# A gated recurrence on one core: the update gate's products, twelve against eight with a sum on VectorE

## The chip, the cores and the metric

One core of a Trainium2 chip runs the whole program. The metric is the device time of one execution in microseconds (us), the median of several runs. Engines are named as in the profile: PE (TensorE matrix products), PEld (its weight loads), DVE (VectorE), ACT (ScalarE), POOL (GpSimd), SP (the queue that issues most DMAs).

## The reference

The input x has 2 sequences of 1024 tokens with 256 features, and cond has one row of 256 for each sequence. A layer with four gated experts and one shared branch (256 to 1024 to 256, tanh-gelu between) is added to x. Over its result runs a recurrence along the tokens, and what it gives is added again:

```python
z = sigmoid(xz[t] + h @ U_z + vz)
r = sigmoid(xr[t] + h @ U_r + vr)
hh = tanh(xh[t] + r * h @ U + vh)
h = (1.0 - z) * h + z * hh        # out[t] = h
```

Here xz, xr and xh are the layer's output times W_z, W_r and W, and vz, vr and vh come from cond. The 1024 steps depend on each other, and each needs three products of the state h (2 rows of 256) with a 256 x 256 matrix.

## The kernel before, in words

**Layout.** Features lie on the 128 partitions, in KC = 2 halves; a step's state for both sequences is 4 numbers on each partition. The tokens are cut into CH = 16 chunks of CT = 64. For each gate one PSUM bank (r_ps, z_ps, c_ps) holds the pre-activations of two chunks; DVE seeds them with the bias (`seed`, L556), and the input's share (xz, xr, xh) is added by the products of `project`.

**Split state.** A product in 32 bits is replaced by three in 16 bits. U is split into u_high and u_mid (fp16), the state into a high half, which is read as the upper 16 bits of the 32-bit number (`h_bits`, bf16), and a low half `h_low` (fp16). HIGH_PRODUCTS are the high half with u_high and u_mid, 2 x 2 blocks each, so 8 products; LOW_PRODUCTS are the low half with u_high, 4 products. Each gate so has 12 products a step, issued by `recur`. A product needs 2 columns only; the moving operand is widened to 20 (H_FILL) or 40 (FILL) columns with zeros that follow the state, so the array has something to stream, and only the last of a sum is 2 columns wide.

**One step on PE** (loop over s, t = s mod 64), written out in this order: 8 high and 4 low products of R (the reset gate), 12 of Z (the update gate), `side(c, t, 0)`, then 8 high and 4 low products of C (the candidate), `side(c, t, 1)`. R's high products wait for the new state (part_ready, H_HIGH), its low ones for `h_low` (H_LOW), C's high ones for `p_cur` (P_HIGH), C's low ones for `p_low` (P_LOW). Between the two, `side` works off a list (SIDE): one unit in window 0, two in window 1, of the next chunk's layer (`up` L699, `down` L717, `project` L733, each in 32 bits). Where a window has no unit, `idle` (L649) streams 256 columns in window 0 and 384 in window 1. In window 1 of t = 1, 17, 33 and 49, one unit is a TURN: two transposes (L739) of the last 16 steps' output into `rows_ps`, a part of the bank z_tanh_ps; they wait until both blends of this step are done (semaphore blended).

**One step on ACT**: tanh of R, of Z, of C (`gate_tanh`, L395), each as soon as PE has counted up preact; then, where due, a gelu of the side work (L389), and once in 16 steps a copy of output rows.

**One step on DVE**, in this order: p_cur = (tanh_r + 1) * h (L610); p_low, its low half (L613); two blends that need tanh_z (L618, L620); side work (seeds, residuals); the scan that makes the new h from tanh_c and the blends (L626); h_low (L629); half_h (L630); the output column out_feat (L635); side work. So the chain of a step is R's products, tanh, p_cur, C's products, tanh, scan.

Of the kernel before, what the change touches and what calls it, by code (L numbers as in the profile page):

```python
# [7 lines left out]
ALU = mybir.AluOpType  # L8
ACT = mybir.ActivationFunctionType
AX = mybir.AxisListType  # L10
# [27 lines left out]
def moe_gru_kernel(nc, x, cond, gate_w, gate_b, time_w, time_b, ew1, eb1, ew2, eb2, sw1, sb1, sw2, sb2,  # L38
# [86 lines left out]
    with ctx:  # L125
        def sb(name, shape, dt=F32):
            return ctx.enter_context(nc.sbuf_tensor(name, shape, dt))
# [57 lines left out]


        h_cur = sb("h_cur", [P, H_FILL // B, 2 * ST])
        h_low = sb("h_low", [P, H_FILL // B, ST], F16)
        p_cur = sb("p_cur", [P, KC, FILL])
        p_low = sb("p_low", [P, KC, FILL], F16)  # L190
        blend = sb("blend", [P, 2 * ST])
# [64 lines left out]
        seeded = sem("seeded")  # L256

        preact = sem("preact")
        act_done = sem("act_done")
        part_ready = sem("part_ready")  # L260
        blended = sem("blended")
# [3 lines left out]
        out_written = [sem(f"out_written{i}") for i in range(2)]  # L265


        PARTS_STEP = 4
        P_HIGH, P_LOW, H_HIGH, H_LOW = 1, 2, 3, 4

        BLEND_STEP = 3
        block = ctx.enter_context(nc.Block())
# [78 lines left out]
        def _(act):  # L351
# [39 lines left out]

            def gate_tanh(s, g):
                c, t = divmod(s, CT)
                act.wait_ge(preact, s * GATES + g + 1)
                act.activation((tanh_r, tanh_z, c_now)[g].rearrange("p (m b) -> p m b", b=B),  # L395
                               gate_v[g][:, c % 2, :, t, :], ACT.Tanh, scale=0.5 / GAIN).then_inc(act_done, 1)

            def copy_rows(n):
                act.wait_ge(turned, n + 1)
# [28 lines left out]
        def _(dve):  # L428
# [9 lines left out]
            dve.memset(nothing[:, :], 0.0)  # L438
            dve.memset(p_cur[:, :, :], 0.0)
            dve.memset(p_low[:, :, :], 0.0)  # L440
            dve.memset(h_low[:, :, :], 0.0)
            dve.memset(h_cur[:, :, :], 0.0).then_inc(part_ready, PARTS_STEP)
            dve.memset(blend[:, :], 0.0)
            link(dve.memset(picked[:, :], 1.0))
# [159 lines left out]
            for s in range(T):  # L604
                c, t = divmod(s, CT)
                parts = s * PARTS_STEP

                dve.wait_ge(act_done, s * GATES + R + 1)
                dve.wait_ge(part_ready, parts + H_HIGH)
                dve.scalar_tensor_tensor(p_cur[:, :, 0:B], sq(tanh_r), 1.0, sq(h_now), ALU.add, ALU.mult  # L610
                                         ).then_inc(part_ready, 1)
                dve.wait_ge(part_ready, parts + PARTS_STEP + P_HIGH)
                dve.tensor_tensor(p_low[:, :, 0:B], p_cur[:, :, 0:B], p_bits[:, :, 1:2 * B:2], ALU.subtract  # L613
                                  ).then_inc(part_ready, 1)

                dve.wait_ge(act_done, s * GATES + Z + 1)
                dve.wait_ge(blended, (s + 1) * BLEND_STEP)
                dve.scalar_tensor_tensor(blend_v[:, :, 0], tanh_z, 1.0, half_s[:, :], ALU.add, ALU.mult  # L618
                                         ).then_inc(blended, 1)
                dve.scalar_tensor_tensor(blend_v[:, :, 1], tanh_z, 1.0, half_h[:, :], ALU.subtract, ALU.mult  # L620
                                         ).then_inc(blended, 1)
                side(c, t, 1)

                dve.wait_ge(act_done, s * GATES + C + 1)
                dve.wait_ge(blended, (s + 1) * BLEND_STEP + 2)
                dve.tensor_tensor_scan(h_cur[:, 0, :], cand, blend[:, :], 0.0, ALU.mult, ALU.add  # L626
                                       ).then_inc(part_ready, 1)
                dve.wait_ge(part_ready, parts + PARTS_STEP + H_HIGH)
                dve.tensor_tensor(h_low[:, 0, :], h_now, h_high, ALU.subtract).then_inc(part_ready, 1)  # L629
                dve.tensor_scalar(half_h[:, :], h_now, -0.5, None, ALU.mult).then_inc(blended, 1)  # L630

                body, row = divmod(s, STEPS)
                if row == 0 and body >= 2:
                    dve.wait_ge(turned, body - 1)
                last = dve.scalar_tensor_tensor(  # L635
                    out_feat[:, body % 2, :, row * B:(row + 1) * B], sq(h_now), h_unscale[:, :],
                    feat[:, :, s * B:(s + 1) * B], ALU.mult, ALU.add)
                if row == STEPS - 1:
                    last.then_inc(body_added, 1)

                if t < CT - 1:
                    side(c, t + 1, 0)

        @block.tensor
        def _(pe):
# [144 lines left out]
            pe.wait_ge(u_split, GATES)  # L790

            HIGH_PRODUCTS = [(m, k, w) for m in range(KC) for k in range(KC) for w in (u_high, u_mid)]
            LOW_PRODUCTS = [(m, k, u_high) for m in range(KC) for k in range(KC)]

            def load(g, product):
# [10 lines left out]
            def recur(s, g, low, product, last_of_sum=False, loaded=False):  # L806
# [11 lines left out]
                if loaded:  # L818
# [2 lines left out]
                return mm(gate_ps[g][:, at:at + width], w[:, g, k, m * P:(m + 1) * P], moving, start=False,  # L821
                          stop=last_of_sum, skip_group_check=True)

            def side(c, t, window):
                for what, *of in SIDE[t, window]:
                    if what == TURN:
# [11 lines left out]
                    elif c < CH - 1:  # L838
# [7 lines left out]
                        else:  # L846
# [3 lines left out]
                                pe.wait_ge(seeded, (c + 2) * GATES * KC)  # L850
                            if g == Z and k == 0:

                                pe.wait_ge(act_done, (c * CT + t) * GATES + Z + 1)
                            project(c + 1, g, m, k)

                real = 0 if c == CH - 1 else sum(what != TURN for what, *_ in SIDE[t, window])
# [5 lines left out]
            for s in range(T):  # L862
# [10 lines left out]
                for product in LOW_PRODUCTS[1:]:  # L873
                    last = recur(s, R, True, product, product is LOW_PRODUCTS[-1])
                last.then_inc(preact, 1)
                for product in HIGH_PRODUCTS:
                    recur(s, Z, False, product)
                for product in LOW_PRODUCTS:
                    last = recur(s, Z, True, product, product is LOW_PRODUCTS[-1])
                last.then_inc(preact, 1)  # L880
                side(c, t, 0)
                load(C, HIGH_PRODUCTS[0])
# [41 lines left out]
```

## Time and profile before

| what | value |
|---|---|
| three runs | 1901.71, 1903.41 (median), 1906.19 us |
| the profiled execution: its time, its span | 1902.25 us, 1900.5 us |
| PE, PEld busy | 1876.4 us (99%), 1728.7 us (91%) |
| DVE, ACT, POOL busy | 1191.2 us (63%), 693.7 us (37%), 199.6 us (11%) |
| starts of R's first product (L800), first and last step | 54.2 and 1894.4 us |
| granted TensorE clock, mean | 0.998 |

The span is from the first to the last recorded instruction; what lies around it (1.75 us) belongs to the execution's own time. The loop over the 1024 steps takes 1840 us of the span. A product's recorded duration holds its way through the array: products that start 0.025 us apart are each recorded with 0.16 to 0.18 us, so the busy share of PE is near 100% wherever the next one starts before the last one's record ends, and says little on whether PE could have started earlier. What a step waits for is read from the starts in the timeline.

### The profile page before, as it was taken

The page shows a single profiled execution, that of the slowest core. Times are in us where ns is not written, and L with a number is a line of the kernel's source. Part 1 is how long each engine was busy: PE and PEld are TensorE (multiplying, and loading weights), DVE is VectorE, ACT ScalarE, POOL GpSimd, SP SyncE. Part 2 cuts the span into 40 slices and gives each one's busy share as a digit, 9 for nine tenths or more (in the row PEclk, how much of TensorE's full clock was granted, in tenths as well). Part 3 has the DMA queues.
Part 4 walks back from the last instruction along what each step waited for, and adds up shares of the span by engine and source line. Part 5 has one row for each costly group of instructions (what it writes and reads, how often), then busy time and mean ns, then how long its engine had stood idle before and what let it go on. Part 6 is the DMA issues. An engine that isn't in the chain of part 4 may idle for free.

```text
span 1900.5 us, 102803 instructions
## 1 busy us (share of the span) xinstructions
PE 1876.4 (99%) x42993; PEld 1728.7 (91%) x42994; DVE 1191.2 (63%) x8422; ACT 693.7 (37%) x3785; POOL 199.6 (11%) x515
## 2 busy tenths in 40 slices
PE   8999999999999999999999999999999999999998
PEld 8999999999999999999999999999999999999766
DVE  5566666666666666666666666665666666666555
ACT  4333333333333333333333333333333333333222
POOL 0110101101020110101101011010101101011000
PEclk9999999999999999999999999999999999999999
DMA  8000000000000000000000000000000000000000
GB/s 317 3 4 5 5 4 5 5 4 5 5 5 5 4 5 5 4 5 5 4 5 5 4 5 5 4 5 5 4 5 4 5 5 4 5 5 4 5 5 4
DMA packets 16910, 23.69 MB, mean 12 GB/s; under 512 B 3584, under 2 KB 15159, under 8 KB 16444
## 3 DMA queue, kind: packets, MB, share of 16 engines
q1 hardware_dynamic: 15280, 17.05, 2.6%
q8 instruction: 336, 5.51, 1.2%
q14 instruction: 130, 1.06, 0.2%
q10 hardware_dynamic: 1164, 0.07, 0.0%
HBM read 15.01 MB, written 2.10 MB: 9 GB/s over the span
## 4 chain that ended last, share of the span: by engine, by line
PE 96%; DVE 1%; ACT 1%; issue 1%; DMA 0%; SPq 0%; DVEq 0%
PE up_ps L699 19%; PE y_ps L717 19%; PE z_ps L821 16%; PE r_ps L821 13%; PE c_ps L821 13%; PE r_ps L800 6%; PE c_ps L800 3%; DVE h_cur L626 1%; PE up_ps L649 1%; ACT rc_tanh_ps L395 1%; PE c_ps L733 1%; PE z_tanh_ps L739 1%; PE r_ps L733 1%; PE z_ps L733 1%; PE y_ps L728 1%
## 5 line engine op out<-in xcount | busy, mean ns | idle before, releaser
L699 PE MATMUL up_ps<-feat,up_w 128*128 128x128 f32 x2528 | 517.8, 302 | 0.0
L717 PE MATMUL y_ps<-hidden,down_w 128*128 128x128 f32 x2528 | 513.4, 300 | 0.0
L797 PEld LDWEIGHTS <-u_high 128*128 128x128 f16 x4096 | 399.3, 97 | 8.2
L626 DVE TENSOR_TENSOR_SCAN h_cur<-rc_tanh_ps,blend 128x8 f32<-128x8 f32 x1024 | 177.4, 173 | 364.5 <-ACT rc_tanh_ps L395 363.0
L395 ACT ACTIVATE rc_tanh_ps<-r_ps 128x4 f32<-128x4 f32 x1024 | 161.8, 158 | 574.8 <-PE r_ps L821 574.7
L699 PEld LDWEIGHTS up_ps<-feat,up_w 128*128 128x128 f32 x2528 | 362.5, 190 | 1.0 <-ACT hidden L389 0.6
L717 PEld LDWEIGHTS y_ps<-hidden,down_w 128*128 128x128 f32 x2528 | 361.2, 190 | 0.4
L821 PEld LDWEIGHTS r_ps<-h_cur,u_mid 128*128 128x128 f16 x4096 | 252.3, 96 | 118.1 <-issue 51.9
L821 PE MATMUL r_ps<-h_cur,u_mid 128*128 128x20 bf16 (+5 forms) x4096 | 338.1, 179 | 0.0
L821 PE MATMUL z_ps<-h_cur,u_mid 128*128 128x20 bf16 (+5 forms) x4096 | 337.6, 179 | 0.0
L821 PE MATMUL z_ps<-h_cur,u_high 128*128 128x20 bf16 (+5 forms) x4096 | 336.5, 178 | 0.0
L821 PE MATMUL c_ps<-p_cur,u_mid 128*128 128x40 bf16 (+10 forms) x4096 | 336.0, 179 | 0.0
L395 ACT ACTIVATE rc_tanh_ps<-c_ps 128x4 f32<-128x4 f32 x1024 | 161.8, 158 | 457.7 <-PE c_ps L821 457.7
L610 DVE SCALAR_TENSOR_TENSOR p_cur<-rc_tanh_ps,h_cur 128x4 f32<-128x4 f32 x1024 | 166.9, 163 | 242.6 <-ACT rc_tanh_ps L395 216.5
L280 POOL TENSOR_TENSOR hidden<-hidden,expert_w 128x128 f32<-128x128 f32 (+3 forms) x416 | 164.2, 395 | 1358.3 <-ACT hidden L389 1358.3
L635 DVE SCALAR_TENSOR_TENSOR out_feat<-h_cur,h_unscale,feat 128x4 f32<-128x4 f32 x1024 | 296.7, 290 | 0.0
L821 PE MATMUL c_ps<-p_cur,u_high 128*128 128x40 bf16 (+6 forms) x3072 | 285.4, 179 | 0.0
L821 PE MATMUL r_ps<-h_cur,u_high 128*128 128x20 bf16 (+3 forms) x3072 | 285.3, 178 | 0.0
L821 PEld LDWEIGHTS c_ps<-p_cur,u_mid 128*128 128x128 f16 x4096 | 255.0, 96 | 31.0 <-issue 20.3
L821 PEld LDWEIGHTS z_ps<-h_cur,u_mid 128*128 128x128 f16 x4096 | 251.7, 96 | 0.0
L821 PEld LDWEIGHTS z_ps<-h_cur,u_high 128*128 128x128 f16 x4096 | 251.7, 96 | 0.0
L821 PE MATMUL z_ps<-h_low,u_high 128*128 128x20 f16 (+1 forms) x4096 | 243.7, 169 | 0.0
(145 smaller groups left out, 3742.6 us busy)
## 6 DMA issues: line engine op xcount, KB each, us to landing
up_w<-in_L_cond_ew SPq DMA_DIRECT2D x4, 1024.0 KB, 9.5
down_w<-in_L_cond_ew SPq DMA_DIRECT2D x4, 1024.0 KB, 10.4
x_rows<-in_x SPq DMA_DIRECT2D x8, 256.0 KB, 4.9
out<-out_rows SPq DMA_DIRECT2D x128, 16.0 KB, 1.8
up_w<-in_L_cond_sw SPq DMA_DIRECT2D x1, 1024.0 KB, 12.3
down_w<-in_L_cond_sw SPq DMA_DIRECT2D x1, 1024.0 KB, 13.1
cf<-in_L_cond_C_r SPq DMA_DIRECT2D x1, 256.0 KB, 9.3
cf<-in_L_cond_C_z SPq DMA_DIRECT2D x1, 256.0 KB, 9.5
```

The lines of the kernel that those rows point to most:

```text
L280: ins = engine.tensor_tensor(cols, cols, w, ALU.mult)
L395: act.activation((tanh_r, tanh_z, c_now)[g].rearrange("p (m b) -> p m b", b=B), gate_v[g][:, c % 2, :, t, :], ACT.Tanh, scale=0.5 / GAIN). ...
L610: dve.scalar_tensor_tensor(p_cur[:, :, 0:B], sq(tanh_r), 1.0, sq(h_now), ALU.add, ALU.mult).then_inc(part_ready, 1)
L626: dve.tensor_tensor_scan(h_cur[:, 0, :], cand, blend[:, :], 0.0, ALU.mult, ALU.add).then_inc(part_ready, 1)
L635: last = dve.scalar_tensor_tensor(out_feat[:, body % 2, :, row * B:(row + 1) * B], sq(h_now), h_unscale[:, :], feat[:, :, s * B:(s + 1) * ...
L649: mm(up_ps[bank][:, IDLE_AT:IDLE_AT + columns], ident16[:, :], keep_warm[:, 0:columns], start=start, stop=True, skip_group_check=True)
L699: last = mm(up_ps[n % 2][:, 0:COLS], up_w[:, e, k, j * P:(j + 1) * P], feat[:, k, c * COLS:(c + 1) * COLS], start=(k == 0), stop=(k == KC ...
L717: last = mm(y_ps[:, m * COLS:(m + 1) * COLS], down_w[:, e, j, m * P:(m + 1) * P], hidden[:, n % TILES_HELD, :], start=False, stop=(m == KC ...
L733: mm(gate_ps[g][:, at:at + COLS], wx[:, g, k, m * P:(m + 1) * P], feat[:, k, c * COLS:(c + 1) * COLS], start=False, stop=False, skip_group ...
L797: pe.ldweights(w[:, g, k, m * P:(m + 1) * P])
L800: return pe.add_instruction(mybir.InstMatmult(name=nc.get_next_instruction_name(), engine=mybir.EngineType.PE, ins=[pe.lower_ap(moving), p ...
L821: return mm(gate_ps[g][:, at:at + width], w[:, g, k, m * P:(m + 1) * P], moving, start=False, stop=last_of_sum, skip_group_check=True)
```

## The change

The state's high half is also written as fp16, `h_high16`, beside `h_low` in one buffer `h_two` of 11 pairs of columns (high, low, and zeros). Z's products are then: 4 of the high half with u_mid (MID_PRODUCTS), into the step's own column t as before; and 4 with u_high (`recur_two`), whose moving operand begins with both halves, so that the high half's product is added into column t - 1 and the low half's into column t. VectorE adds the two columns (`z_sum`), from which ScalarE takes the tanh, and then clears column t, which the next step uses as its second column. At t = 0 there is no column before it, and the 12 products stay.

```diff
+        h_two = sb("h_two", [P, 1 + H_FILL // B, ST], F16)
+        z_sum = sb("z_sum", [P, ST])
+        h_high16, h_low = h_two[:, 0, :], h_two[:, 1:, :]
...
-        PARTS_STEP = 4
-        P_HIGH, P_LOW, H_HIGH, H_LOW = 1, 2, 3, 4
+        PARTS_STEP = 6
+        P_HIGH, P_LOW, Z_CLEAR, H_HIGH, H_LOW, H_HIGH16 = 1, 2, 3, 4, 5, 6
...
-                act.wait_ge(preact, s * GATES + g + 1)
-                act.activation((tanh_r, tanh_z, c_now)[g].rearrange("p (m b) -> p m b", b=B),
-                               gate_v[g][:, c % 2, :, t, :], ACT.Tanh, scale=0.5 / GAIN).then_inc(act_done, 1)
+                if g == Z:
+                    act.wait_ge(z_summed, s + 1)
+                    before_tanh = z_sum[:, :].rearrange("p (m b) -> p m b", b=B)
+                else:
+                    act.wait_ge(preact, s * GATES + g + 1)
+                    before_tanh = gate_v[g][:, c % 2, :, t, :]
+                act.activation((tanh_r, tanh_z, c_now)[g].rearrange("p (m b) -> p m b", b=B), before_tanh,
+                               ACT.Tanh, scale=0.5 / GAIN).then_inc(act_done, 1)
...
+                dve.wait_ge(preact, s * GATES + Z + 1)
+                here = gate_v[Z][:, c % 2, :, :, :]
+                if t == 0:
+                    dve.tensor_copy(sq(z_sum[:, :]), here[:, :, 0, :]).then_inc(z_summed, 1)
+                else:
+                    dve.tensor_reduce(sq(z_sum[:, :]), here[:, :, t - 1:t + 1, :].rearrange("p m t b -> p m b t"),
+                                      AX.X, ALU.add).then_inc(z_summed, 1)
                 dve.wait_ge(part_ready, parts + PARTS_STEP + P_HIGH)
                 dve.tensor_tensor(p_low[:, :, 0:B], p_cur[:, :, 0:B], p_bits[:, :, 1:2 * B:2], ALU.subtract
                                   ).then_inc(part_ready, 1)
+                dve.wait_ge(z_summed, s + 1)
+                dve.memset(here[:, :, t, :], 0.0).then_inc(part_ready, 1)
...
                 dve.tensor_tensor(h_low[:, 0, :], h_now, h_high, ALU.subtract).then_inc(part_ready, 1)
+                dve.tensor_copy(h_high16, h_high).then_inc(part_ready, 1)
                 dve.tensor_scalar(half_h[:, :], h_now, -0.5, None, ALU.mult).then_inc(blended, 1)
...
+            MID_PRODUCTS = [(m, k, u_mid) for m in range(KC) for k in range(KC)]
...
+            def recur_two(s, product, last_of_sum):
+
+                m, k, w = product
+                c, t = divmod(s, CT)
+                at = (c % 2) * REGION + m * COLS + (t - 1) * B
+                width = 2 * B if last_of_sum else min(H_FILL, RANK - at)
+                return mm(gate_ps[Z][:, at:at + width], w[:, Z, k, m * P:(m + 1) * P],
+                          h_two[:, 0:width // B, k * B:(k + 1) * B], start=False, stop=last_of_sum,
+                          skip_group_check=True)
...
-                                pe.wait_ge(act_done, (c * CT + t) * GATES + Z + 1)
+                                pe.wait_ge(part_ready, (c * CT + t + 1) * PARTS_STEP + Z_CLEAR)
...
-                for product in HIGH_PRODUCTS:
+                for product in MID_PRODUCTS:
                     recur(s, Z, False, product)
-                for product in LOW_PRODUCTS:
-                    last = recur(s, Z, True, product, product is LOW_PRODUCTS[-1])
+                if t == 0:
+                    for product in LOW_PRODUCTS:
+                        recur(s, Z, False, product)
+                    for product in LOW_PRODUCTS:
+                        last = recur(s, Z, True, product, product is LOW_PRODUCTS[-1])
+                else:
+                    pe.wait_ge(part_ready, parts + H_HIGH16)
+                    for product in LOW_PRODUCTS:
+                        last = recur_two(s, product, product is LOW_PRODUCTS[-1])
                 last.then_inc(preact, 1)
```

On PE, in a step of the middle of a chunk, this stood between R's last product and C's first before. Of the eight rows of Z's high products, alternating between u_high and u_mid, the last three are shown:

```order
L821 MATMUL z_ps<-h_cur,u_mid 128x20
L821 MATMUL z_ps<-h_cur,u_high 128x20
L821 MATMUL z_ps<-h_cur,u_mid 128x20
L821 MATMUL z_ps<-h_low,u_high 128x20 x3
L821 MATMUL z_ps<-h_low,u_high 128x2
L699 MATMUL up_ps<-feat,up_w 128x128 [waits gelu_done]
L797 LDWEIGHTS u_high
L800 MATMUL c_ps<-p_cur,u_high 128x40 [waits part_ready]
```

And with the change, from R's last product on:

```order
L841 MATMUL r_ps<-h_two,u_high 128x2
L841 MATMUL z_ps<-h_cur,u_mid 128x20 x4
L850 MATMUL z_ps<-h_two,u_high 128x20 [waits part_ready]
L850 MATMUL z_ps<-h_two,u_high 128x20 x2
L850 MATMUL z_ps<-h_two,u_high 128x4
L736 MATMUL y_ps<-hidden,down_w 128x128
L817 LDWEIGHTS u_high
L820 MATMUL c_ps<-p_cur,u_high 128x40 [waits part_ready]
```

Four products of Z are gone, and the fifth of the eight that are left has a new wait on DVE.

On DVE a step's row of work was this before, from p_cur to out_feat (the scan stands here as the SCALAR_TENSOR_TENSOR that writes h_cur):

```order
L610 SCALAR_TENSOR_TENSOR p_cur<-rc_tanh_ps,h_cur 128x2x2 [waits part_ready,act_done]
L613 TENSOR_TENSOR p_low<-p_cur 128x2x2 [waits part_ready]
L618 SCALAR_TENSOR_TENSOR blend<-z_tanh_ps,half_s 128x4 [waits blended,act_done]
L620 SCALAR_TENSOR_TENSOR blend<-z_tanh_ps,half_h 128x4
L626 SCALAR_TENSOR_TENSOR h_cur<-rc_tanh_ps,blend 128x8 [waits blended,act_done]
L629 TENSOR_TENSOR h_low<-h_cur 128x4 [waits part_ready]
L630 TENSOR_SCALAR half_h<-h_cur 128x4
L635 SCALAR_TENSOR_TENSOR out_feat<-h_cur,h_unscale,feat 128x2x2
```

With the change it is this:

```order
L618 SCALAR_TENSOR_TENSOR p_cur<-rc_tanh_ps,h_cur 128x2x2 [waits part_ready,act_done]
L626 TENSOR_REDUCE z_sum<-z_ps 128x4 [waits preact]
L629 TENSOR_TENSOR p_low<-p_cur 128x2x2 [waits part_ready]
L632 MEMSET z_ps 128x2x2 [waits z_summed]
L636 SCALAR_TENSOR_TENSOR blend<-z_tanh_ps,half_s 128x4 [waits blended,act_done]
L638 SCALAR_TENSOR_TENSOR blend<-z_tanh_ps,half_h 128x4
L644 SCALAR_TENSOR_TENSOR h_cur<-rc_tanh_ps,blend 128x8 [waits blended,act_done]
L647 TENSOR_TENSOR h_two<-h_cur 128x4 [waits part_ready]
L648 CAST h_two<-h_cur 128x4
L649 TENSOR_SCALAR half_h<-h_cur 128x4
L654 SCALAR_TENSOR_TENSOR out_feat<-h_cur,h_unscale,feat 128x2x2
```

z_sum has come in between p_cur and p_low, the clearing between p_low and the blends, and the fp16 copy between h_low and half_h. On ACT the order is the same; the tanh of Z waits for z_sum in place of PE.

## Rows read from the trace of the kernel before

**Rows 1.** The page: the chain that ended last, its shares by engine.

```profile
PE 96%; DVE 1%; ACT 1%; issue 1%; DMA 0%; SPq 0%; DVEq 0%
```

**Rows 2.** Groups of instructions by form: count, then busy us, mean ns, idle.

```profile
L649 PE MATMUL up_ps<-keep_warm,ident 128*128 128x256 bf16 x109 | 29.5, 271 | 0.0
```

**Rows 3.** Timeline of one step with side work: start us, us, engine and instruction.

```profile
1109.15 0.18 PE L800 MATMUL r_ps<-h_cur,u_high 128*128 128x20 bf16 x1
...
1109.21 0.16 DVE L630 TENSOR_SCALAR half_h<-h_cur 128x4 f32<-128x4 f32 x1
...
1109.45 0.18 PE L821 MATMUL z_ps<-h_cur,u_high 128*128 128x20 bf16 x1
...
1109.65 0.24 PE L821 MATMUL z_ps<-h_low,u_high 128*128 128x20 f16 x4
1109.75 0.47 PE L717 MATMUL y_ps<-hidden,down_w 128*128 128x128 f32 x2
1109.81 0.16 DVE L610 SCALAR_TENSOR_TENSOR p_cur<-rc_tanh_ps,h_cur 128x4 f32<-128x4 f32 x1 [0.15 <-ACT rc_tanh_ps L395]
1109.92 0.16 ACT L395 ACTIVATE z_tanh_ps<-z_ps 128x4 f32<-128x4 f32 x1
1110.01 0.17 DVE L613 TENSOR_TENSOR p_low<-p_cur 128x4 f16<-128x4 f32 x1
1110.05 0.18 PE L800 MATMUL c_ps<-p_cur,u_high 128*128 128x40 bf16 x1
...
1110.11 0.16 DVE L618 SCALAR_TENSOR_TENSOR blend<-z_tanh_ps,half_s 128x4 f32<-128x4 f32 x1
...
1110.19 0.15 DVE L620 SCALAR_TENSOR_TENSOR blend<-z_tanh_ps,half_h 128x4 f32<-128x4 f32 x1
...
1110.26 0.18 PE L800 MATMUL c_ps<-p_low,u_high 128*128 128x40 f16 x1
...
1110.72 0.17 DVE L626 TENSOR_TENSOR_SCAN h_cur<-rc_tanh_ps,blend 128x8 f32<-128x8 f32 x1 [0.38 <-ACT rc_tanh_ps L395]
```

**Rows 4.** Timeline of one step of the last chunk, which has no side work.

```profile
1807.27 0.18 PE L800 MATMUL r_ps<-h_cur,u_high 128*128 128x20 bf16 x1 [0.18 <-DVE h_cur L626]
...
1807.87 0.27 PE L649 MATMUL up_ps<-keep_warm,ident 128*128 128x256 bf16 x1
1807.93 0.16 DVE L610 SCALAR_TENSOR_TENSOR p_cur<-rc_tanh_ps,h_cur 128x4 f32<-128x4 f32 x1 [0.32 <-ACT rc_tanh_ps L395]
...
1808.15 0.18 PE L800 MATMUL c_ps<-p_cur,u_high 128*128 128x40 bf16 x1
```

**Rows 5.** Timeline of PE: R's first product, 23 and 21 steps later.

```profile
1150.55 0.18 PE L800 MATMUL r_ps<-h_cur,u_high 128*128 128x20 bf16 x1
...
1844.55 0.18 PE L800 MATMUL r_ps<-h_cur,u_high 128*128 128x20 bf16 x1
```

**Rows 6.** Timeline of a step with a TURN, from the second blend on.

```profile
1122.79 0.15 DVE L620 SCALAR_TENSOR_TENSOR blend<-z_tanh_ps,half_h 128x4 f32<-128x4 f32 x1
...
1123.00 0.39 PE L739 MATMUL z_tanh_ps<-ident,out_feat 128*32 128x128 f32 x2
...
1123.34 0.10 PEld L797 LDWEIGHTS <-u_high 128*128 128x128 f16 x1
...
1123.55 0.18 PE L800 MATMUL r_ps<-h_cur,u_high 128*128 128x20 bf16 x1
```

**Rows 7.** Timeline of DVE in the setup: reduces and what comes behind one.

```profile
11.56 0.87 DVE L462 TENSOR_REDUCE seg_part<-feat 128x4 f32<-128x684 f32 x1 [0.87 <-ACT feat L375]
12.35 0.15 DVE L458 SCALAR_TENSOR_TENSOR cond_silu<-cond_tanh,small_cols 128x4 f32<-128x4 f32 x1
...
15.79 0.16 DVE L469 TENSOR_REDUCE seg_part<-seg_part 128x4 f32<-128x12 f32 x1
```

**Rows 8.** Groups by form: the seeds of C on DVE.

```profile
L556 DVE COPY c_ps<-gate_bias 128x128 f32<-128x128 f32 x32 | 9.0, 284 | 0.0
```

**Rows 9.** Windows: busy of PE, PEld, DVE, ACT, POOL, granted clock, DMA, GB/s.

```profile
1790.00:1890.00 100.00, 93.47 (x2200) 67.22 (x2197) 58.52 (x451) 27.69 (x173) 0.00 (x0) 1.00 0.02 4
```

More of the change, by code:

```diff
@@ L187, in moe_gru_kernel @@
         h_cur = sb("h_cur", [P, H_FILL // B, 2 * ST])
-        h_low = sb("h_low", [P, H_FILL // B, ST], F16)
+        h_two = sb("h_two", [P, 1 + H_FILL // B, ST], F16)
+        z_sum = sb("z_sum", [P, ST])
+        h_high16, h_low = h_two[:, 0, :], h_two[:, 1:, :]
         p_cur = sb("p_cur", [P, KC, FILL])
@@ L258, in moe_gru_kernel @@
         preact = sem("preact")
+        z_summed = sem("z_summed")
         act_done = sem("act_done")
@@ L440, in _ @@
             dve.memset(p_low[:, :, :], 0.0)
-            dve.memset(h_low[:, :, :], 0.0)
+            dve.memset(h_two[:, :, :], 0.0)
             dve.memset(h_cur[:, :, :], 0.0).then_inc(part_ready, PARTS_STEP)
```

## The prediction

> **What bounds the kernel now.** The chain that ended last comes first. It is put down to PE with 96% [rows 1], which would make every product that is taken away count. But it follows recorded durations, and a product's record is longer than its claim on the array, so the second view is the timeline of one step, read by starts.
>
> In a step with side work [rows 3], R's first product starts at 1109.15. Z's twelve run from 1109.45 to 1109.75: 0.30 us, 0.025 each. At 1109.75 follows the side unit, two products of 32 bits, and at 1110.05 C's first product. On the other side, p_cur starts at 1109.81 and takes 0.16, so its data are there at 1109.97. C starts 0.08 after that. In the last chunk, where window 0 holds a short idle product only [rows 4], p_cur ends at 1808.09 and C starts at 1808.15, 0.06 later; the one idle product began at 1807.87, and where two of the side unit take 0.30, it was through long before. So 0.06 is the way from DVE to PE, and in the full step PE is late by some 0.02: the side unit behind Z ends just after p_cur could have been used. From R's start to C's start it is 0.90 in the full step and 0.88 in the last chunk.
>
> How much this is over a step is read more finely from many: from 1109.15 [rows 3] to 1150.55 [rows 5] there are 23 steps, 1.800 us each; from 1807.27 [rows 4] to 1844.55 [rows 5] there are 21, 1.775 each. The last chunk computes the same recurrence with R, Z and C as long as before, but its PE has time to spare. Its 1.775 is the chain R, tanh, p_cur, C, tanh, scan and back alone. So the products of Z are in the way by 0.025 us a step, not by their 0.30.
>
> **The change part by part.**
>
> *Four products fewer.* PE is through with Z 4 x 0.025 = 0.10 earlier. What was late by 0.025 is then early, and p_cur sets C's start. The gain in such a step is 0.025, and 0.075 of the 0.10 turns into waiting. How many steps are full: the idle product of 256 columns stands 109 times [rows 2], 64 of them in the last chunk, so 45 in the other 15 chunks (3 each). Of 960 steps 915 have a unit in window 0. The 15 with t = 0 keep twelve products, which leaves 900: 900 x 0.025 = 22.5 us. The two step lengths are good to a few ns, so 0.022 to 0.027, or 19.8 to 24.3 us.
>
> *The new wait of PE.* h_high16 goes where half_h now starts, 0.06 after R's first product [rows 3]; with 0.16 and 0.06 of way it is there at 0.28, and the product that waits comes at 0.40 (twelve of R, four of Z). It costs nothing as long as this 0.12 lasts.
>
> *z_sum ahead of p_low.* This is the place to look at, as C's low products need p_low. p_low starts at 1110.01, ends at 1110.18 and with 0.06 of way is usable at 1110.24; its product started at 1110.26 and would now be due at about 1110.235. So p_low has no time left to give. z_sum waits for Z's sum: now tanh_z starts 0.20 after Z's last product, at 1109.92 [rows 3]; with the last product 0.10 earlier the sum is there at about 1109.82. By then p_cur is just being issued at 1109.81. The second blend starts 0.08 after the first, which takes 0.16 [rows 3]: independent work overlaps on DVE. So z_sum starts at about 1109.89. p_low waits for p_cur's data until 1110.01 anyhow. z_sum delays it only if it holds DVE for over 0.12. No reduce from PSUM stands in the trace. The nearest rows are reduces in the setup: one takes 0.87, and the next instruction starts 0.79 after it, 0.08 before its end; a small one takes 0.16 [rows 7]. So a small one should hold DVE for 0.08; the other end is the whole 0.16 and the 0.03 or 0.04 until p_low starts behind p_cur (p_cur ends at 1109.97), 0.19 to 0.20. I take 0.08, and nothing is lost.
>
> The Trainium skill speaks against this: VectorE: DVE Perf Modes, section The DRAIN you can't avoid, says that the next operation cannot issue until the pipeline of the one before has emptied. The blends and the reduce above do not agree with it, as each is followed before its end. By it z_sum would start at p_cur's end and p_low at z_sum's; what that costs is the third rival below.
>
> *tanh_z, the clearing, the blends.* z_sum ends at 1110.05; with 0.04 of way and 0.16, tanh_z ends at 1110.25, against 1110.08 now. The clearing lies before the first blend and has 0.2 us for itself. The blends move by 0.17 to 1110.28 and 1110.36, and the second ends at 1110.51. The scan needs them at 1110.70 (1110.72 now [rows 3], C being 0.025 earlier). Cover 0.19: nothing.
>
> *The turning steps lose it.* A TURN waits for the second blend, since its transposes write the bank that tanh_z lies in. Now the blend ends at 1122.94 and the transposes start at 1123.00; the last of the two transposes and two side products behind it starts at 1123.34, with R's next weights loading beside it. That is 0.11 from one to the next, so PE is free at 1123.45, and R comes at 1123.55 [rows 6]: 0.10 to spare. Moved by 0.17, PE is free at 1123.62, while R would be due at 1123.525. Such a step lengthens by about 0.095. There are 4 in each of 15 full chunks but for the very first, 59: 5.6 us. Bounds: 0, if the transposes close up, and 0.195 each, 11.5 us, if none of the spare can be used. In the last chunk an idle product follows, and the spare nearly covers it.
>
> *The fp16 copy on DVE* moves half_h and out_feat by 0.08. p_cur finds DVE free in a plain step (0.15 idle before it [rows 3]), so 0.07 is left. Behind out_feat lie C's seeds, 30 in the loop, 0.28 each [rows 8]; there p_cur can come up to 0.08 later: 0 to 2.4 us, I take 1.
>
> **Sum.** -22.5 + 5.6 + 1 = -15.9. The profiled execution took 1902.25 us, of which the span is 1900.5; the changed one should take 1886.4. The median of the runs is 1.2 above the profiled one, so **1887.5 us**, with its own range from 1903.4 - 24.3 = 1879 to 1903.4 - 19.8 + 11.5 + 2.4 = 1898.
>
> **The rivals.**
>
> *No gain left* (0.07). PE stalls at the new wait before Z's fifth product by the 0.075 that is spare or more, or the side unit is late for another reason, and C starts where it does now. For: no weight load that waits for DVE stands among 20-column products now. Against: p_low's wait is met in time and delays nothing. The full step stays at 1.800, the turning steps lose 0.07 each (0.17 less 0.10), 4.1 us, and the seeds 1: 1908.5, slower by 0.27%.
>
> *z_sum holds p_low back* (0.05), the one clearly on the other side. If z_sum holds DVE from 1109.89 for 0.19, p_low starts 0.07 later, and C's low products, tanh, scan and the next step with it: 1.845 a full step, +0.045 x 900 = 40.5; 0.07 in the other 123 steps is 8.6; the turning steps add some 2: 1954.5. It decides from a hold of 0.12, and from 0.145 the step is longer than now. For: no small independent reduce is recorded. Against: rows 3 and rows 7. A hold from 0.12 to 0.145 (a further 0.06) gives 1887 to 1913.
>
> *Every instruction of DVE waits for the end of the one before* (0.02). z_sum then starts at 1109.97, p_low at 1110.13, 0.12 late; full steps take 1.895: 900 x 0.095 + 123 x 0.12 = 100, or 2003 us. The overlapping blends speak against it. It is what the page named above would do here.
>
> *Each product counts in full* (0.02), as the chain's 96% reads: 900 x 0.10 = 90 less, 1813. Against: in rows 4 PE has nothing to do and C still waits for p_cur.
>
> *PE's clock falls* (0.01), as it idles 0.08 more a step. Against: in the last chunk PE waits for p_cur as it would here, PEld is busy 67%, and the granted clock stayed at 1.00, its 2.4 GHz [rows 9]. If it did fall, the products' 0.025 would double: over 2000.
>
> That the change does less than it says is excluded by the order of instructions: eight products in all but 16 of the 1024 steps.
>
> **How the numbers follow.** The forecast has 0.77. Its range, and half of the cases between, take it to 1900; 1879 to 1900 holds about 8 in 10. A measurement of this kernel can tell about 0.2% (3.8 us) from no change. Faster by that: the forecast, half of the cases between and the full count, 0.82. Within it: the other half of the cases between, 0.03. Slower: no gain (just beyond 0.2%), the two on DVE, the clock, 0.15.
>
> **What would show it.** In the profile after, full steps take 1.775, and C's first product starts 0.06 after p_cur's end in all of them. z_sum starts 0.08 after p_cur, p_low 0.20 after it as now. tanh_z starts 0.17 later in the step. The transposes start some 0.17 later against R, and steps with a TURN last about 1.87. The prediction is wrong if p_low moves, if C's start does not, or if the granted clock leaves 1.00.

## The result and the profile after

The median after is **1899.91 us** (19 runs, 1896.91 to 1906.23) against 1903.15 (19 runs of before on the same chips): a ratio of 0.9978 with the 95% interval [0.9969, 0.9988]. The kernel is faster, as forecast, but by 0.22% where the forecast said 0.84%: 3.2 us in place of 15.9. The profiled execution after took 1901.32 us, its span 1899.4, its mean granted clock was 0.991. Two runs of the experiments below lie far above the others of their kernel, one of kernel 1 (2591.42 us) and one of kernel 4 (2180.48 us, at a granted clock of 0.556), and are left out there.

The step does what the prediction said. The timeline of one step with side work, of the kernel after (start us, us, engine and instruction), beside [rows 3]:

```profile
1109.53 0.18 PE L820 MATMUL r_ps<-h_cur,u_high 128*128 128x20 bf16 x1
...
1109.59 0.16 DVE L648 CAST h_two<-h_cur 128x4 f16<-128x4 bf16 x1
...
1109.83 0.25 PE L841 MATMUL z_ps<-h_cur,u_mid 128*128 128x20 bf16 x4
...
1109.93 0.24 PE L850 MATMUL z_ps<-h_two,u_high 128*128 128x20 f16 x4
...
1110.03 0.47 PE L736 MATMUL y_ps<-hidden,down_w 128*128 128x128 f32 x2
1110.19 0.16 DVE L618 SCALAR_TENSOR_TENSOR p_cur<-rc_tanh_ps,h_cur 128x4 f32<-128x4 f32 x1
...
1110.27 0.15 DVE L626 TENSOR_REDUCE z_sum<-z_ps 128x4 f32<-128x8 f32 x1
1110.39 0.17 DVE L629 TENSOR_TENSOR p_low<-p_cur 128x4 f16<-128x4 f32 x1
1110.41 0.18 PE L820 MATMUL c_ps<-p_cur,u_high 128*128 128x40 bf16 x1
...
1110.46 0.18 ACT L403 ACTIVATE z_tanh_ps<-z_sum 128x4 f32<-128x4 f32 x1 [0.30 <-DVE z_sum L626]
...
1110.67 0.16 DVE L636 SCALAR_TENSOR_TENSOR blend<-z_tanh_ps,half_s 128x4 f32<-128x4 f32 x1
...
1110.75 0.15 DVE L638 SCALAR_TENSOR_TENSOR blend<-z_tanh_ps,half_h 128x4 f32<-128x4 f32 x1
...
1111.07 0.17 DVE L644 TENSOR_TENSOR_SCAN h_cur<-rc_tanh_ps,blend 128x8 f32<-128x8 f32 x1 [0.17 <-ACT rc_tanh_ps L403]
...
1111.30 0.18 PE L820 MATMUL r_ps<-h_cur,u_high 128*128 128x20 bf16 x1
```

Z's eight products start 0.20 before the side unit, not 0.30. C starts 0.06 after p_cur's end (1110.35), the step takes 1.775. z_sum starts 0.08 after p_cur and takes 0.15, p_low starts 0.20 after p_cur as before. What moved is the end of the DVE work: the second blend starts 0.32 before the scan, where it was 0.53 in [rows 3]. This stretch between the start of the second blend and that of the scan is what the rest turns on.

Taken over all steps (starts of R's first product, 1023 differences), the loop takes 1839.3 us, before 1840.2. The forecast, 15.9 less, would be 1824.3. Against 1.7755 a step, the excess after is made of these:

| steps | count | excess, us |
|---|---|---|
| plain, and t = 0 | 880 | 1.2 |
| with a TURN | 61 | 6.1 |
| t = 26, behind a seed of C | 15 | 1.3 |
| late (0.03 to 0.32 longer than the others) | 52 | 9.2 |
| in or beside a stretch at the lower clock | 15 | 5.2 |

In before, the excess of 23.8 is the 0.025 of the full steps and 1.5 us of 25 late steps; no step of the loop lies at the lower clock in its profile. So two things stand between forecast and result: **late steps and the clock**.

A late step, the timeline of the kernel after at step 23:

```profile
96.18 0.16 DVE L636 SCALAR_TENSOR_TENSOR blend<-z_tanh_ps,half_s 128x4 f32<-128x4 f32 x1
...
96.26 0.15 DVE L638 SCALAR_TENSOR_TENSOR blend<-z_tanh_ps,half_h 128x4 f32<-128x4 f32 x1
96.39 0.16 ACT L403 ACTIVATE rc_tanh_ps<-c_ps 128x4 f32<-128x4 f32 x1 [0.24 <-PE c_ps L841]
...
96.86 0.17 DVE L644 TENSOR_TENSOR_SCAN h_cur<-rc_tanh_ps,blend 128x8 f32<-128x8 f32 x1 [0.46 <-ACT rc_tanh_ps L403]
...
97.09 0.18 PE L820 MATMUL r_ps<-h_cur,u_high 128*128 128x20 bf16 x1 [0.18 <-DVE h_cur L644]
```

The view names tanh of C as what the scan waited for, but that was done at 96.55, and the scan starts 0.31 after it, not 0.02 or 0.03 as at 1111.07 above. It starts 0.60 after the second blend began. The other kind, step 14 of the same kernel, has the second blend 0.27 behind the first in place of 0.08:

```profile
79.92 0.16 DVE L636 SCALAR_TENSOR_TENSOR blend<-z_tanh_ps,half_s 128x4 f32<-128x4 f32 x1
80.19 0.16 DVE L638 SCALAR_TENSOR_TENSOR blend<-z_tanh_ps,half_h 128x4 f32<-128x4 f32 x1
80.45 0.17 DVE L644 TENSOR_TENSOR_SCAN h_cur<-rc_tanh_ps,blend 128x8 f32<-128x8 f32 x1
```

Counted through the trace, these are not any instructions: outside the stretches at the lower clock, every late scan and late blend is a DVE instruction whose number leaves 63 when divided by 128 (its semaphore waits counted as instructions). One in 128 *may* start late; whether it costs something depends on where in the step it falls. After, it cost 0.28 as the scan (17 times), 0.12 as the second blend (16) and 0.12 as the fp16 copy (about half of 17), often with a little more in the next step; as p_cur, p_low, the clearing or out_feat nothing. A step has 14 DVE instructions now and had 11. The page's row of the queue that carries instructions (packets, MB, share), before and after:

```profile
q14 instruction: 130, 1.06, 0.2%
q14 instruction: 154, 1.26, 0.2%
```

The 24 more are the 3072 more DVE instructions divided by 128, so this queue seems to bring DVE's instructions in pieces of 128. The trace has the packets' own times too: one starts 0.65 to 0.95 us (median 0.67) behind the start of each of the 17 late scans, and 0.64 to 0.70 behind each of the 16 late second blends. So the late instruction did not wait for that packet, which comes behind it.

The clock, windows of the kernel after (us, busy of PE, PEld, DVE, ACT, POOL, granted clock, DMA, GB/s):

```profile
700.00:734.00 34.00, 33.56 (x725) 29.86 (x724) 25.56 (x213) 13.14 (x71) 1.60 (x4) 1.00 0.02 5
734.40:751.40 17.00, 17.00 (x278) 14.88 (x278) 9.51 (x82) 3.79 (x23) 0.37 (x1) 0.50 0.01 2
751.40:785.00 33.60, 33.49 (x718) 30.16 (x715) 26.78 (x208) 13.78 (x73) 5.23 (x14) 1.00 0.02 6
```

From 734.4 to 751.4 the granted clock is 0.50, PE's 1.2 GHz; R's first product comes at 740.01 and again at 742.56, a step of 2.55. A second stretch in the loop, from 283.8, lasts 3.4 us. Over the 19 runs the clock was 0.984 to 0.996, and the time rose by about 0.8 us for each 0.001 that it was lower.

The stretches start at like places. The one at 734.4 begins in step 58 of chunk 5, the one at 283.8 in the first step behind chunk 1, counted from 0. In the profiles of kernels 3, 4, 6 and 8 the clock falls eight more times in the first fifteen chunks, each time in the last six steps of an odd chunk or in the first step behind one. The kernel cuts a product's columns at the end of the gate's bank (`RANK - at`), and odd chunks lie in its second half. Just before the fall, half of R's eight high products have 12 columns in place of 20:

```profile
733.05 0.17 PE L841 MATMUL r_ps<-h_cur,u_high 128*128 128x12 bf16 x1
```

In the last chunk, which has no side work, it falls in the change at step 52 and in kernel 8 already at steps 5, 33 and 46. All columns of a step's products with u_high and u_mid add up to 808 in most steps and to 476 in the last step of an odd chunk; before the change these were 886 and 516. The runs of before are not free of it: of the 44 taken beside the experiments, four had a clock of 0.984 to 0.991 and took 1906.71 to 1915.08 us.

The TURN steps came as forecast, 0.100 each on average for 0.095. Beside [rows 6], after:

```profile
1123.18 0.15 DVE L638 SCALAR_TENSOR_TENSOR blend<-z_tanh_ps,half_h 128x4 f32<-128x4 f32 x1
...
1123.39 0.39 PE L758 MATMUL z_tanh_ps<-ident,out_feat 128*32 128x128 f32 x2
...
1123.84 0.18 PE L820 MATMUL r_ps<-h_cur,u_high 128*128 128x20 bf16 x1
```

The step began at 1121.96, so it took 1.88. The transposes start 0.21 after the second blend's start as before, and 1.43 into the step where it was 1.25.

### The profile page after: what moved, and what is told of

The parts are those of the page before. It is cut to its first block, busy times and chain, and to the rows that moved or that the text cites. A ratio compares the mean times of both kernels' runs of the same rounds, so it can differ in the third digit from the quotient of the medians.

```text
span 1899.4 us, 97811 instructions
## 1 busy us (share of the span) xinstructions
PE 1853.4 (98%) x38961; PEld 1633.5 (86%) x38962; DVE 1453.8 (77%) x11494; ACT 712.9 (38%) x3785; POOL 198.8 (10%) x515
## 4 chain that ended last, share of the span: by engine, by line
PE 89%; DVE 5%; ACT 3%; issue 2%; DMA 0%; SPq 0%; DVEq 0%
PE y_ps L736 18%; PE up_ps L718 18%; PE r_ps L841 13%; PE c_ps L841 12%; PE c_ps L820 6%; PE r_ps L820 6%; PE z_ps L841 5%; PE z_ps L850 4%; ACT rc_tanh_ps L403 3%; DVE h_cur L644 2%; DVE p_cur L618 1%; PE z_tanh_ps L758 1%; PE c_ps L752 1%; PE z_ps L752 1%; PE r_ps L752 1%
## 5 line engine op out<-in xcount | busy, mean ns | idle before, releaser
L403 ACT ACTIVATE z_tanh_ps<-z_sum 128x4 f32<-128x4 f32 x1024 | 181.6, 177 | 311.2 <-DVE z_sum L626 305.7
L649 DVE TENSOR_SCALAR half_h<-h_cur 128x4 f32<-128x4 f32 x1024 | 265.3, 259 | 0.0
L841 PE MATMUL z_ps<-h_cur,u_mid 128*128 128x20 bf16 (+5 forms) x4096 | 259.5, 178 | 0.0
L850 PE MATMUL z_ps<-h_two,u_high 128*128 128x20 f16 x4032 | 241.1, 169 | 0.2
L392 ACT ACTIVATE hidden<-up_ps,small_cols 128x128 f32<-128x128 f32 x632 | 231.1, 366 | 16.9 <-PE up_ps L718 15.6
L654 DVE SCALAR_TENSOR_TENSOR out_feat<-h_cur,h_unscale,feat 128x4 f32<-128x4 f32 x1024 | 222.7, 218 | 0.0
## 6 DMA issues: line engine op xcount, KB each, us to landing
down_w<-in_L_cond_ew SPq DMA_DIRECT2D x4, 1024.0 KB, 10.3
```

Of the source, the lines that this page charges most:

```text
L392: act.activation(hidden[:, n % TILES_HELD, :], up_ps[n % 2][:, 0:COLS], ACT.Gelu_apprx_tanh, bias=small_cols[:, at:at + 1]).then_inc(gelu_ ...
L654: last = dve.scalar_tensor_tensor(out_feat[:, body % 2, :, row * B:(row + 1) * B], sq(h_now), h_unscale[:, :], feat[:, :, s * B:(s + 1) * ...
L850: return mm(gate_ps[Z][:, at:at + width], w[:, Z, k, m * P:(m + 1) * P], h_two[:, 0:width // B, k * B:(k + 1) * B], start=False, stop=last ...
```

## The experiments

The theory was: the gain a full step is 0.025 as forecast; 6 us go to the TURN steps; and what is missing beyond that is the late DVE instruction, whose delay the later blends no longer cover, and the clock. Rivals: Z's four products give less than 0.025 a step; DVE's new work costs in plain steps; the late steps come from side units or transfers.

**1. The products alone.** The kernel before without Z's four products of the high half with u_high; this part of the product for z is left out.

```diff
-                for product in HIGH_PRODUCTS:
+                for product in HIGH_PRODUCTS[1::2]:
```

> The kernel before without Z's four products of the high half with u_high, so that part of z is left out; VectorE and ScalarE as before. Theory (the four products were in the way by 0.025 us in 900 steps, and other things took that back in the changed kernel): full steps 1.775, steps with a TURN as the others, time about 1903.2 - 22.5 = 1881, up to 1886 if the granted clock falls here too (to 0.99). Rival (the products were never worth that much): 1890 or more with full steps over 1.785.

Measured: 1888.45 us (five runs), ratio 0.9913 [0.9895, 0.993], clock 0.987 to 0.993. That lies between what the theory and the rival said. Its trace is not of one of these runs, so none of its steps is read here. The gain is 15 us, not 22, at a lower clock than before's (0.995 or more in 9 of 11 runs beside it), with none of DVE's new work in it. So the lower clock comes without VectorE's sum too.

**2. The same with the clock held.** As 1, and 40 columns in place of 20 for the products that stream from h_low; z again lacks that part.

```diff
-        h_low = sb("h_low", [P, H_FILL // B, ST], F16)
+        h_low = sb("h_low", [P, FILL // B, ST], F16)
...
-                width = B if last_of_sum else min(FILL if g == C else H_FILL, RANK - at)
+                width = B if last_of_sum else min(FILL if g == C or low else H_FILL, RANK - at)
```

> The kernel before the change without Z's four products of the high half with u_high (so a part of the product for z is left out, and VectorE does what it did before), and with 40 columns in place of 20 for the products that stream from h_low (R's and Z's four low ones). Theory: the 0.025 of 900 full steps are all that four products give, and what the kernel without them at 20 columns lacked of it (1889 at a clock of 0.987 to 0.993) is the clock; with the clock back at 0.996 to 0.998 it takes 1881 us (1879 to 1883). Rival (what it lacked is something else in the step): 1888 to 1890 at whatever clock, with plain steps over 1.778 in its profile.

Measured: 1879.82 us, ratio 0.9869 [0.9845, 0.9893], profile's clock 0.997. Its loop takes 1817.6 us, 22.55 less than before's 1840.16, beside the forecast's 22.5 (0.4 of it is of the steps with t = 0, which the change leaves as they are). It has 25 late steps at 0.07 each, as many as before has. So what kernel 1 lacked came back with the wider products and the clock.

**3. VectorE's part alone.** The changed kernel with twelve products for Z in every step, so with the sum and the clearing, but no product fewer.

```diff
-                if t == 0:
+                if True:
```

> The changed kernel with all twelve products of Z in every step; the sum, the clearing and the fp16 copy on VectorE stay. Theory: full steps stay at 1.800, p_low where it was, and the cost of the VectorE part shows alone: a TURN step longer by 0.10 to 0.13 (6 to 8 us) and one VectorE instruction in 128 that comes late, in places no longer covered, some 8 us more than before; granted clock 0.998; time 1915 to 1920. Rival (VectorE's work costs little and the loss is TensorE's clock): 1903 to 1908.

Measured: 1923.28 us, ratio 1.0099 [1.0084, 1.0115], clock 0.993 to 0.997. Its profile's loop is 20.2 us above before's, in terms: TURN steps 7.1, late steps 9.5, seeds 1, clock 2.5; full steps are at 1.800. VectorE's part so costs 20 us, none of it in plain steps. The clock falls here too, with all products, only less (two stretches, 10.2 us together); by about that much the time lies above what was expected.

**4. The TURN as second unit.** The changed kernel with the transposes behind the side products of their window, not ahead of them.

```diff
+    for slot in TURNS:
+        SIDE[slot].append(SIDE[slot].pop(0))
```

> The changed kernel with the TURN as the second unit of its window, behind the side unit, in place of the first. Theory: the transposes no longer wait with PE idle, steps with a TURN fall from 1.885 to about 1.78 to 1.80, 61 x 0.09 = 5.5 us less: 1894. Rival (the wait for the blend is hidden behind something else): 1898 to 1901.

Measured: 1894.00 us (five runs), ratio 0.9946 [0.9928, 0.9964], 5.9 below the change. The 61 TURN steps lose 0.5 us together. The timeline of one in this kernel:

```profile
1115.88 0.47 PE L721 MATMUL up_ps<-feat,up_w 128*128 128x128 f32 x2
1115.92 0.15 DVE L641 SCALAR_TENSOR_TENSOR blend<-z_tanh_ps,half_h 128x4 f32<-128x4 f32 x1
...
1116.18 0.38 PE L761 MATMUL z_tanh_ps<-ident,out_feat 128*32 128x128 f32 x2
...
1116.47 0.18 PE L823 MATMUL r_ps<-h_cur,u_high 128*128 128x20 bf16 x1
```

The side products now fill the time until the blends are done; the transposes come 0.26 after the second blend's start and no longer hold R up: the TURN steps of this kernel have a median of 1.778, in place of 1.884.

**5. 40 columns everywhere.** The changed kernel with H_FILL = 40, to give PE more to stream.

```diff
-H_FILL = 20
+H_FILL = 40
```

> The changed kernel with H_FILL 40 in place of 20: R's and Z's products stream as many columns as C's, which start 0.025 us apart as well. Theory (TensorE's clock falls in stretches because PE streams less): step lengths the same, granted clock back to 0.997 or 0.998, time 5 to 6 us less: 1894, and runs closer together. Rival (the clock falls whatever the columns): 0.991 and 1900; or the wider products start further apart than 0.025 and full steps get longer than 1.776.

Measured: 2007.94 us, ratio 1.0544 [1.0526, 1.0563]. The clock was 0.997 to 0.998 in every run, with none of the loop at 1.2 GHz, so this half is as the clock theory has it; but the steps take 1.89. The timeline says why:

```profile
1001.38 0.21 PE L841 MATMUL r_ps<-h_cur,u_mid 128*128 128x40 bf16 x1
1001.42 0.21 PE L841 MATMUL r_ps<-h_cur,u_high 128*128 128x40 bf16 x1
1001.46 0.21 PE L841 MATMUL r_ps<-h_cur,u_mid 128*128 128x40 bf16 x1
...
1001.63 0.18 PE L820 MATMUL r_ps<-h_two,u_high 128*128 128x40 f16 x1
1001.66 0.21 PE L841 MATMUL r_ps<-h_two,u_high 128*128 128x40 f16 x3
1001.73 0.30 PE L841 MATMUL z_ps<-h_cur,u_mid 128*128 128x40 bf16 x4
```

Products of 40 columns that read h_cur (every fourth 16-bit number) start 0.04 apart, not 0.025; three that read h_two (40, 30 and 2 columns) take from 1001.66 to 1001.73, still 0.025 each. As a test of the clock's price this kernel is spoilt; the next one widens only what is free.

**6. 40 columns from h_two only.**

```diff
-        h_two = sb("h_two", [P, 1 + H_FILL // B, ST], F16)
+        h_two = sb("h_two", [P, 1 + FILL // B, ST], F16)
...
-                width = B if last_of_sum else min(FILL if g == C else H_FILL, RANK - at)
+                width = B if last_of_sum else min(FILL if g == C or low else H_FILL, RANK - at)
...
-                width = 2 * B if last_of_sum else min(H_FILL, RANK - at)
+                width = 2 * B if last_of_sum else min(FILL, RANK - at)
```

> The changed kernel with 40 columns in place of 20 for the products that stream from h_two (R's four low ones and Z's four of the high half with the low one), the added columns being zeros; products from h_cur keep 20. At 40 columns these started 0.025 apart in the run with 40 everywhere, so the step stays. Theory (some 5 us of the missing gain are the stretches at 1.2 GHz): clock 0.997 to 0.998 as before the change, 1895 us (1893 to 1897). Rival (the clock does not hang on these products, or costs nothing at the end): clock 0.984 to 0.996 and 1900 as the change. If the wider products do cost time, plain steps are longer than 1.778.

Measured: 1897.22 us, ratio 0.9966 [0.9954, 0.9979], clock 0.995 to 0.998 (mean 0.996, the change 0.992). The steps touched by the lower clock are 5 with 1.2 us, for 15 with 5.2. Plain steps stay at 1.776. The direction is the theory's; the gain over the medians is 2.7 us, some 2 less than expected.

**7 and 8. The late instruction moved on purpose.** The changed kernel with two one-column clearings more a step behind out_feat (a seed or residual counts as one), so that a step has 16 DVE instructions and the same one is hit every eighth step. With eight clearings in the setup that is p_low, with two the scan.

```diff
+            for _ in range(8):
+                dve.memset(pad[:, pad_at[0]:pad_at[0] + 1], 0.0)
+                pad_at[0] += 1
...
+                for _ in range(2 - side_count(c, t, 1) - side_count(c, t + 1, 0)):
+                    dve.memset(pad[:, pad_at[0]:pad_at[0] + 1], 0.0)
+                    pad_at[0] += 1
```

> The changed kernel with two tiny clearings more on VectorE behind out_feat in each step (a seed or a residual counts as one of them) and eight in the setup, so that a step has 16 instructions and the one in 128 that starts late is always p_low, where a late start cost nothing in the profile of the change. Theory (the late instruction costs where the later blends have taken its cover): the 52 late steps and their 9.2 us vanish, plain steps stay at 1.775 to 1.778, 1891 us (1889 to 1893). Rival (the long steps come from something else, side units or transfers, and the place in the count is chance): as many long steps as in the change, 1900. Third possibility: the two clearings get in the way of p_cur; then plain steps grow by 0.01 to 0.06, 10 to 60 us, and it says nothing of the rest but by its list of long steps.

> The same two clearings a step, but two in the setup in place of eight, so that the one in 128 is always the scan. It differs from the run before it by six tiny clearings in the setup alone. Theory: some 127 steps with a late scan, 0.28 to 0.31 each, 36 to 40 us, in place of the 9.2 of the change: 1926 to 1931 us, 35 to 40 above the run before it. Rival (the place in the count is chance): the same time as the run before it.

Measured: p_low **1889.62** us, ratio 0.9925 [0.9911, 0.9938]; scan **1927.03**, ratio 1.0126 [1.0112, 1.014]. Six clearings of one column in the setup make 37.4 us. In the first profile not one step is late; in the second 113 late scans show, 0.60 to 0.63 behind the second blend's start as in the change. The other 15 times the instruction hit is the wait just ahead of the scan, and that scan is in time, 0.32 to 0.33 behind. A late one:

```profile
77.51 0.15 DVE L646 SCALAR_TENSOR_TENSOR blend<-z_tanh_ps,half_h 128x4 f32<-128x4 f32 x1
78.12 0.17 DVE L652 TENSOR_TENSOR_SCAN h_cur<-rc_tanh_ps,blend 128x8 f32<-128x8 f32 x1 [0.46 <-ACT rc_tanh_ps L405]
```

By 0.28 each the 113 make 32 us. The rest is mostly the clock, which was 0.992 to 0.997 for p_low and 0.985 to 0.991 for the scan: of the 42.8 us between the two profiled loops, the 27 steps in or beside a stretch at the lower clock hold 8. That side units or transfers made the late steps is refuted, as those are the same in both. The instruction queue has 169 packets in both, 39 more than before for 5008 and 5002 more instructions on DVE.

**9 and 10. The same on the kernel before.** Five clearings a step bring it to 16 instructions; nine in the setup put the late one on p_low, four on the scan.

```diff
+            for _ in range(4):
+                dve.memset(pad[:, pad_at[0]:pad_at[0] + 1], 0.0)
+                pad_at[0] += 1
...
+                for _ in range(5 - side_count(c, t, 1) - side_count(c, t + 1, 0)):
+                    dve.memset(pad[:, pad_at[0]:pad_at[0] + 1], 0.0)
+                    pad_at[0] += 1
```

> The same with nine clearings in the setup in place of four, so that the late one is always p_low. It is the ground for the run before it. Theory: no late steps, 1903 less 1.5, 1901.5 us (1900.5 to 1903), if the five clearings themselves cost nothing; what it is above that is their own price, and is taken off the run before it too.

> The kernel before the change with five tiny clearings more a step behind out_feat (a seed or a residual counts as one of them) and four in the setup: 16 instructions a step, so that the one in 128 that starts late is always the scan. Theory (a late scan costs less here, as the event it waits for lies 0.17 earlier in the step; its late starts in the profile of before cost 0.08 each): 128 x 0.08 = 10 us in place of the 1.5 that late starts cost now, 1912 us (1910 to 1914). Rival (a late scan costs 0.28 wherever the blends stand, and only its share of the late starts changed): 128 x 0.28 = 36 us, 1938.

Measured: p_low 1902.64 us, ratio 0.9998 [0.9989, 1.0006]; scan 1913.34, ratio 1.0047 [1.0033, 1.0061]. Putting the late one on the scan costs 10.7 us here and 37.4 in the changed kernel. A late scan of the kernel before, padded:

```profile
79.73 0.15 DVE L628 SCALAR_TENSOR_TENSOR blend<-z_tanh_ps,half_h 128x4 f32<-128x4 f32 x1
...
80.34 0.17 DVE L634 TENSOR_TENSOR_SCAN h_cur<-rc_tanh_ps,blend 128x8 f32<-128x8 f32 x1 [0.46 <-ACT rc_tanh_ps L397]
```

The delay is the same, 0.61 behind the second blend. There 0.53 were idle anyhow [rows 3], so 0.08 is left; after the change 0.32 are, so 0.28. Here too 113 scans are late, which makes 9 us, and 32 in the changed kernel. The two profiled loops of this kernel lie 9.45 apart.

**11. All three remedies.** The changed kernel with 4, 6 and 7's eight clearings together.

> The changed kernel with three things: the transposes of a TURN as second unit of their window, the two clearings a step with eight in the setup, and 40 columns for the products from h_two. Theory: the three losses add, 5.6 for the TURN steps, 9.2 for the late instruction, 4 to 6 for the clock, so 1880 us (1878 to 1884), below both kernels by over 1%, and nearly the 1881 that 0.025 a step for all steps would give. Rival (what one remedy gives back another loss takes): not below 1888.

Measured: **1881.30** us, ratio 0.9883 [0.987, 0.9897], clock 0.995 to 0.998. It is 18.6 below the change and 22 below before: the three losses add (5.9, 2.7 and 10.3 one by one make 18.9). No late step is in its profile, and its TURN steps lose 0.3 us in all.

## Why the prediction missed, step by step

- *Four products fewer* held: plain steps at 1.775, C 0.06 behind p_cur; kernel 2 has 22.55 us for the 22.5, where the rival of the full count said 90.
- *The new wait of PE* held: Z's products that wait start without a gap, at 1109.93.
- *z_sum ahead of p_low* held: it started 0.08 after p_cur, and p_low didn't move. The three rivals on this place (no gain, z_sum in the way, DVE waiting for each end) fell with it. The last of these rested on the Trainium skill's section The DRAIN you can't avoid (VectorE: DVE Perf Modes), which the prediction read without its exception: it adds that a next operation which is not held starts earlier. The Trainium skill's section Two Vector instructions with no wait between them, on the same page, says which instructions are held until earlier ones have finished, by the partitions at which their inputs and outputs start. The operands here all begin at the same partition, and the trace agrees: z_sum started 0.08 after p_cur, which took 0.16.
- *The turning steps* held: 6.1 us for 5.6. *The fp16 copy*: 1.3 us for 1, but in 15 steps only, those at t = 26. There half_h took 0.39 in most, and the seed behind it pushed p_cur back by 0.10, which made the step 0.08 longer. The seeds at t = 24, where half_h took 0.16, cost nothing.
- **The failed step is *tanh_z, the clearing, the blends***: "The scan needs them at 1110.70 ... Cover 0.19: nothing." The blends did move, by 0.18 for 0.17, and the scan of a plain step was not held up by them. But the idle time between second blend and scan, 0.53 before and 0.32 after, was also the cover of the one DVE instruction in 128 that starts late. It was read from a single step, in which no instruction was late. Its price went from 1.5 us to 9.2, shown by kernels 7 to 10.
- **The clock was dismissed too early.** Rows 9 showed 1.00 with little work on PE, and the rival of a fall got 0.01, priced as if the clock fell for good (over 2000). It fell in stretches, 5.2 us in the profile. The reason given for the price, that the products' 0.025 would double, is not what the rows show: at 1.2 GHz R's products of 20 columns start 0.026 to 0.028 apart but for the first, and the side unit's 32-bit products 0.21 to 0.35 apart, where 0.11 to 0.19 is usual. Kernels 1, 2 and 6 show the clock and its time coming back with wider products. In the first fifteen chunks the falls come where the kernel cuts its own products narrower. That this sets them off is not shown: no run widens those products alone, and the kernel before cuts its products at the same steps. Why the clock held in the last chunk of before's profile stays open.

15.0 us lay between the forecast loop and the profiled one. 7.7 are the late steps (9.2 less the 1.5 of before) and 5.2 the clock; 0.5 the TURN steps, 0.3 the seeds; the rest is in the few ns of the plain steps.

## What to carry to other kernels

Slack that one plain step shows isn't free to use: ask of the whole trace what the longest start-to-start distance between the same two instructions is, and price the slack against that. Where a loop adds instructions to an engine, count them per turn, since a rare delay that repeats by instruction count falls elsewhere in the loop, and a padding of one cheap instruction can move it to a place where it costs nothing. Where products are taken off PE, look at the granted clock of stretches of every kind and of several runs, not at one, and put the losses back one by one, as here, before the change itself is given up.

## What was not expected of the hardware

- One DVE instruction in 128 can start late, at a fixed place in the count, by some 0.3 us for the scan and 0.19 for a blend behind another. The packets of the instruction queue (130, 154, 169) rise by one for each 128 DVE instructions more, and one of them starts some 0.67 us behind a late scan's start. So the late place goes with the packets of this queue, but the instruction does not wait for the packet that follows it; what holds it is not shown.
- Products of 40 columns start 0.04 apart from the strided h_cur and 0.025 from h_two, whose numbers lie together in pairs; at 20 columns both are at 0.025.
- The granted clock dropped to 0.50 for up to 17 us with PE recorded as busy throughout (17.00 of 17.00), when four of a step's 36 small products were gone. With all 36, in kernel 3, it dropped for 6.8 and 3.4 us.
